# One sorted array of 544 tiles in place of two of 288, in a routed layer of experts

### What does this kernel compute?

```python
xn = layernorm(x)
x1 = xn + scan_block(xn);  a = x1 + dense_ffn(rmsnorm(x1))      # D_FF = 688
scores = sigmoid(xn @ gate_w.T)                                 # 32 experts
tki = top8 of (scores + bias) within the best 4 of 8 groups     # 8 experts for each token
tkw = 2.5 * scores[tki] / sum(scores[tki])
routed = sum over the 8 of tkw * ((silu(xn @ w_gate[e].T) * (xn @ w_up[e].T)) @ w_down[e].T)
shared = (silu(xn @ sh_gate.T) * (xn @ sh_up.T)) @ sh_down.T
out = x + a + routed + shared
```

### Which lines change?

The first half is sorted as before, into tiles 0 to 287: whole pairs, odd whole tiles, and one open tile for each expert. The second half's rows of an expert go first into what the first half left free in that expert's open tile, then into whole pairs at the end of the array, and the rest into single tiles between. The array has 64 x 8 + 32 = 544 tiles, so the loop has 272 pairs in place of 288. Pairs sure to have one expert are 0 to 96 and 191 to 271: 178 in place of 192. The loop now waits for the second half's scatter before it loads pair 112, since open tiles may begin at tile 224. Zeros are written beforehand to 64 and 94 tiles in place of 64 and 64. The first half's gather still starts after 144 pairs; its sums are spread over the loop at 15/16 of a pair for each step in place of 25/24. The table of each tile's expert is made once, for 544 tiles, in group 4, in place of once for each half, in groups 1 and 4.

```diff
-    NTILE = HT * K + E
-    PAIRS = NTILE // 2
-    ALL = HALVES * PAIRS
+    HALF_ROWS = HT * K * P
+    NTILE = NT * K + E
+    ALL = NTILE // 2
     NSLOT = NTILE * P
 
 
-    FULL_TILES = HT * K
-    SAME = FULL_TILES // 2 - E
-    USED = FULL_TILES - E
-    SPAN = NSLOT
+    SAME = -(-(HALF_ROWS - E * (2 * P - 1)) // (2 * P))
+    OWN = -(-(HALF_ROWS - E * (P - 1)) // P)
+    FIRST_HALF = HT * K + E
+    LATE_SAME = -(-(HALF_ROWS - E * P - E * (2 * P - 1)) // (2 * P))
+    LATE_PAIRS_AT = NTILE - 2 * LATE_SAME
...
-    sorted_rows = [nc.dram_tensor(f"sorted_rows{h_}", [SPAN, ROW], F32).ap() for h_ in range(HALVES)]
-    results = [nc.dram_tensor(f"results{h_}", [NSLOT, D], F32).ap() for h_ in range(HALVES)]
...
+    sorted_rows = nc.dram_tensor("sorted_rows", [NSLOT, ROW], F32).ap()
+    results = nc.dram_tensor("results", [NSLOT, D], F32).ap()
...
-            return n % PAIRS < SAME
-
-        def pair_rows(of_halves, n):
-
-            at_row = n % PAIRS * 2 * P
-            return of_halves[n // PAIRS][at_row:at_row + 2 * P, :].rearrange("(s p) w -> p s w", p=P)
+            return n < SAME or n >= ALL - LATE_SAME
+
+        def pair_rows(of_tiles, n):
+
+            return of_tiles[n * 2 * P:(n + 1) * 2 * P, :].rearrange("(s p) w -> p s w", p=P)
+
+        def needs_second_half(n):
+
+            return 2 * n + 1 >= OWN
 
         SUMS = 4
 
         def sum_after(n):
 
-            return [(j // SUMS, j % SUMS) for j in range(HT * SUMS) if PAIRS + 6 + j * 25 // 24 == n]
+            return [(j // SUMS, j % SUMS) for j in range(HT * SUMS) if FIRST_HALF // 2 + 6 + j * 15 // 16 == n]
...
-            for half in range(HALVES):
-                sp.dma_start(sorted_rows[half][USED * P:NSLOT, :]
-                             .rearrange("(t p) w -> p t w", p=P),
-                             pad_row.unsqueeze(1).to_broadcast([P, NTILE - USED, ROW])).then_inc(padded[half], 16)
...
+            for k, (lo, hi) in enumerate(((OWN - 1, FIRST_HALF), (FIRST_HALF, LATE_PAIRS_AT))):
+                sp.dma_start(sorted_rows[lo * P:hi * P, :].rearrange("(t p) w -> p t w", p=P),
+                             pad_row.unsqueeze(1).to_broadcast([P, hi - lo, ROW])).then_inc(padded[k], 16)
+
+            def turn_tile_experts():
+                sp.wait_ge(te_ready, 1)
+                sp.dma_start(te_dram.rearrange("k (p c) -> p k c", c=TE_C), te_u[:, :, :]).then_inc(te_stored, 16)
+                sp.wait_ge(te_stored, 16)
                 for k in range(2):
...
+                    sp.dma_start(te_row[:, k * NTILE:(k + 1) * NTILE], te_dram[k:k + 1, 0:NTILE]
                                  ).then_inc(te_loaded, 16)
...
-                if g == 1:
-                    turn_tile_experts(0)
                 if g == 4:
-                    turn_tile_experts(1)
+                    turn_tile_experts()
                 if g == 5:
                     sp.wait_ge(routing_done, 2)
-                    for half in range(HALVES):
-                        sp.wait_ge(padded[half], 16)
+                    for k in range(2):
+                        sp.wait_ge(padded[k], 16)
...
-                    if m + RING == PAIRS:
+                    if m + RING < ALL and needs_second_half(m + RING) and not needs_second_half(m + RING - 1):
                         scattered_all(sp, 1)
                     if m + RING < ALL:
...
-                            out=sorted_rows[half],
+                            out=sorted_rows[0:(FIRST_HALF if half == 0 else NTILE) * P, :],
                             out_offset=bass.IndirectOffsetOnAxis(ap=slots[:, half * HT + t, k:k + 1], axis=0),
                             in_=rows_of[half][:, t, :], in_offset=None).then_inc(scattered[half][t // PIECE], 16)
...
-                results_stored(pool, PAIRS * (half + 1))
+                results_stored(pool, FIRST_HALF // 2 if half == 0 else ALL)
...
                         pool.indirect_dma_start(
-                            out=gathered_at[place(i)][:, k, :], out_offset=None, in_=results[half],
+                            out=gathered_at[place(i)][:, k, :], out_offset=None,
+                            in_=results[0:(FIRST_HALF if half == 0 else NTILE) * P, :],
                             in_offset=bass.IndirectOffsetOnAxis(ap=slots[:, i, k:k + 1], axis=0)
                         ).then_inc(gathered[place(i)], 16)
...
-            def r_bases():
-
-                do(nc.vector.tensor_copy(full_u, ne))
+            def r_bases(half):
+
+                if half == 0:
+                    do(nc.vector.tensor_copy(full_u, ne))
+                else:
+                    do(tt(left, held, ne, ALU.add))
+                    do(tsc(left, left, -float(P), 0.0, ALU.add, ALU.max))
+                    nc.vector.tensor_copy(full_u, left)
+                    do(tsc(cut, held, -1.0, float(P), ALU.mult, ALU.add))
+                    do(tsc(left, left, float(P - 1), None, ALU.add))
+                    do(nc.vector.tensor_copy(tiles_u, left))
+                    do(tsc(tiles_u, tiles_u, P.bit_length() - 1, None, ALU.logical_shift_right))
+                    nc.vector.tensor_copy(single, tiles_u)
...
+                if half == 0:
+                    bases_first()
+                else:
+                    bases_second()
+
+            def bases_first():
+
+                nc.vector.memset(ones_e, 1.0)
+                nc.vector.tensor_copy(shared_at, expert_u)
                 tt(odd, full, two, ALU.subtract)
-                tsc(cut_part, full, float(P), None, ALU.mult)
+                do(tsc(cut_part, full, float(P), None, ALU.mult))
                 do(nc.vector.tensor_tensor_scan(endt, ones_e, two, 0.0, ALU.mult, ALU.add))
                 do(nc.vector.tensor_tensor_scan(end_odd, ones_e, odd, 0.0, ALU.mult, ALU.add))
+                tt(held, ne, cut_part, ALU.subtract)
                 tt(base, endt, two, ALU.subtract)
                 tsc(cut, two, float(P), None, ALU.mult)
                 do(tsc(end_odd, end_odd, first_odd, None, ALU.add))
-                tt(apart_part, part_at, end_odd, ALU.subtract)
+                do(tsc(shared_at, shared_at, first_shared, None, ALU.add))
                 do(tt(apart, end_odd, odd, ALU.subtract))
                 do(tt(apart, apart, endt, ALU.subtract))
+                do(tt(apart_part, shared_at, end_odd, ALU.subtract))
                 tsc(base, base, float(P), 1.0, ALU.mult, ALU.add)
                 tsc(apart_part, apart_part, float(P), None, ALU.mult)
                 do(tsc(apart, apart, float(P), None, ALU.mult))
...
+            def bases_second():
+
+                tt(single, single, two, ALU.subtract)
+                do(nc.vector.tensor_tensor_scan(sum_two, ones_e, two, 0.0, ALU.mult, ALU.add))
+                do(nc.vector.tensor_tensor_scan(end_single, ones_e, single, 0.0, ALU.mult, ALU.add))
+                tsc(cut_part, two, float(P), None, ALU.mult)
+                tsc(base, shared_at, float(P), 1.0, ALU.mult, ALU.add)
+                do(tsc(end_late, sum_two, late_tiles, float(NTILE), ALU.subtract, ALU.add))
+                do(tsc(end_single, end_single, last_shared, 1.0, ALU.add, ALU.add))
+                tt(cut_part, cut_part, cut, ALU.add)
+                do(tt(base, base, held, ALU.add))
+                tt(apart, end_late, two, ALU.subtract)
+                do(tt(apart_part, end_single, single, ALU.subtract))
+                tt(apart_part, apart_part, end_late, ALU.subtract)
+                do(tt(apart, apart, shared_at, ALU.subtract))
+                tsc(apart_part, apart_part, float(P), None, ALU.mult)
+                do(tsc(apart, apart, float(P), -float(P), ALU.mult, ALU.add))
...
+            def r_tile_experts():
+
+                def count_ended(out, ends):
+                    do(tt(te_cmp, tile_f.unsqueeze(2).to_broadcast([P, TE_C, E]),
+                          ends.unsqueeze(1).to_broadcast([P, TE_C, E]), ALU.is_ge))
+                    do(nc.vector.tensor_reduce(out, te_cmp, AX_X, ALU.add))
+
+                def take_from():
+                    do(tt(te_val, te_val, te_f, ALU.subtract))
+                    do(tt(te_val, te_val, te_from, ALU.mult))
+                    do(tt(te_f, te_f, te_val, ALU.add))
...
+                count_ended(te_f, endt)
+                tsc(te_from, tile_f, first_odd, None, ALU.is_ge)
+                count_ended(te_val, end_odd)
+                take_from()
+                tsc(te_from, tile_f, first_shared, None, ALU.is_ge)
+                do(tsc(te_val, tile_f, first_shared, None, ALU.subtract))
+                take_from()
+                do(tsc(te_from, tile_f, last_shared, None, ALU.is_gt))
+                count_ended(te_val, end_single)
+                do(tsc(te_val, te_val, float(E - 1), None, ALU.min))
+                take_from()
+                do(tsc(te_from, tile_f, late_tiles, float(NTILE), ALU.add, ALU.is_ge))
+                count_ended(te_val, end_late)
+                take_from()
```

(56 more changed lines are left out.)

### What does the profiler show before the change?

One profiled execution on the slowest core, in us unless ns is written; L12 is line 12 of the kernel. 1 busy time (PEld: TensorE's weight loads), 2 busy tenths in 40 slices (PEclk: granted clock), 3 DMA queues, 4 the chain that ended last, 5 costly groups with the idle time before them and its releaser, 6 DMA issues.

```text
span 1817.6 us, 27587 instructions
## 1 busy us (share of the span) xinstructions
PE 1728.4 (95%) x8358; PEld 1277.1 (70%) x8360; DVE 1009.1 (56%) x2896; ACT 652.5 (36%) x1349; POOL 1031.5 (57%) x1042
## 2 busy tenths in 40 slices
PE   7796899799979999999999999999999999999996
PEld 3463565466658888888998888888999766666663
DVE  7588555733324444445554666666777445555555
ACT  6520222122234444444444444444444322222220
POOL 0001777777777777773001766666653277777770
PEclk9797899899989999999999999999999999999998
DMA  5971333236689999997556998999988634433331
GB/s 165 329 239 46 134 139 129 106 128 253 228 283 291 298 292 299 294 295 236 175 176 198 298 288 272 285 281 278 280 267 260 206 116 123 123 111 110 109 110 34
DMA packets 264216, 376.42 MB, mean 207 GB/s; under 512 B 29972, under 2 KB 228744, under 8 KB 263816
## 3 DMA queue, kind: packets, MB, share of 16 engines
q1 hardware_dynamic: 214776, 231.96, 40.9%
q0 software_dynamic: 49152, 142.67, 23.6%
q10 hardware_dynamic: 144, 0.03, 0.0%
HBM read 190.52 MB, written 184.03 MB: 206 GB/s over the span
## 4 chain that ended last, share of the span: by engine, by line
PE 74%; POOL 14%; issue 5%; DVE 4%; DMA 1%; ACT 1%; SPq 0%; DVEq 0%; POOLq 0%
PE ps L1351 29%; POOL sorted_rows L552 14%; PE ps L1365 14%; PE ps L1264 11%; PE ps L1339 7%; PE ps L1281 6%; PE ps L1184 2%; PE ps L1177 1%; PE ps L1217 1%; PE ps L1246 1%; PE ps L1233 1%; PE ps L1256 1%; DMA big<-in_x 1%; DMA parts<-arena 1%; DVE big L1014 1%
## 5 line engine op out<-in xcount | busy, mean ns | idle before, releaser
L563 POOL DMA_INDIRECT xe<-results,slots x384 | 388.0, 1010 | 379.9 <-DMA results<-arena 198.6
L1351 PE MATMUL ps<-arena 128*128 128x256 f32 (+1 forms) x3072 | 577.2, 336 | 11.4 <-DVE arena L1105 10.7
L1351 PEld LDWEIGHTS ps<-arena 128*128 128x128 f32 x3072 | 456.4, 191 | 105.0 <-ACT arena L681 64.4
L552 POOL DMA_INDIRECT sorted_rows<-big,slots x256 | 260.5, 1018 | 246.1 <-DVEq L873 168.3
L1105 DVE COPY arena<-big 128x512 f32 x384 | 160.0, 438 | 351.1 <-PE ps L1351 326.4
L1365 PE MATMUL ps<-big,arena 128*128 x1152 | 296.6, 380 | 0.3 <-DVE arena L1113 0.3
L552 POOL DMA_INDIRECT sorted_rows<-xe,slots x256 | 249.0, 973 | 78.0 <-issue 78.0
L1264 PE MATMUL ps<-arena,w 128*128 128x512 f32 x640 | 289.4, 595 | 0.0
L654 ACT ACTIVATE arena<-ps 128x512 f32<-128x512 f32 (+1 forms) x128 | 76.3, 596 | 565.4 <-PE ps L1264 521.4
L994 DVE TENSOR_TENSOR arena<-arena,ps 128x512 f32<-128x512 f32 (+1 forms) x128 | 88.0, 688 | 314.8 <-ACT arena L654 313.3
L686 ACT ACTIVATE arena<-ps 128x256 f32<-128x256 f32 x288 | 110.3, 383 | 381.9 <-PE ps L1351 381.9
(11 more groups left out here) (185 smaller groups left out, 1390.3 us busy)
## 6 DMA issues: line engine op xcount, KB each, us to landing
arena<-sorted_rows SPq DMA_DIRECT2D x288, 288.0 KB, 3.8
results<-arena SPq DMA_DIRECT2D x288, 256.0 KB, 3.7
sorted_rows<-big SPq DMA_DIRECT2D x2, 9216.0 KB, 48.4
big<-in_x SPq DMA_DIRECT2D x32, 512.0 KB, 4.7
xe<-results,slots POOLq DMA_INDIRECT x384, 3.9
out<-xe SPq DMA_DIRECT2D x48, 128.0 KB, 3.8
big<-in_wexp SPq DMA_DIRECT2D x1, 5632.0 KB, 20.4
parts<-arena SPq DMA_DIRECT2D x9, 512.0 KB, 3.3
```

The lines of the kernel that those rows point to most:

```text
L552: pool.indirect_dma_start(out=sorted_rows[half], out_offset=bass.IndirectOffsetOnAxis(ap=slots[:, half * HT + t, k:k + 1], axis=0), in_=ro ...
L563: pool.indirect_dma_start(out=gathered_at[place(i)][:, k, :], out_offset=None, in_=results[half], in_offset=bass.IndirectOffsetOnAxis(ap=s ...
L1351: last = mm(ps[:, 2 + n % 2, (2 * u + s) * P:(2 * u + end) * P], wgu[n % 2][:, s, at_w:at_w + INNER], rT[n % 2][:, (2 * c + s) * P:(2 * c ...
```

### How long did it take before?

| what | value |
|---|---|
| median of three runs | 1818.65 us (1818.15 to 1820.66) |
| profiled execution, span on the chip | 1817.6 us |
| mean granted clock of TensorE, share of full speed | 0.973 |
| PE busy | 1728.4 us, 95% |
| POOL busy | 1031.5 us, 57% |
| DVE busy | 1009.1 us, 56% |
| chain that ended last: PE | 74% of the span |
| chain that ended last: POOL scatter (L552) | 14% of the span |

### What happened to the run time?

| kernel | median | runs | range |
|---|---|---|---|
| before | 1819.66 us | 4 | 1818.15 to 1820.86 us |
| changed | 1774.34 us | 4 | 1773.21 to 1775.07 us |

What follows compares the result with a forecast made beforehand. PE was taken to set the expert loop's pace, busy for all but 0.9 of 905 us. 1818.65 - 50.2 for 16 pairs + 0.5 for steps before the loop = 1769 us, range 1764 to 1775 us.

Steps and rivals of the forecast that it cites:

- sixteen turns of a loop that PE paces: Expert loop: 14 pairs of one expert at 3.13 us and two others, 6.4 us, go; 50.2 us less in all.
- The earlier wait: Loop's wait for the second half's scatter: last issue ends at 836.8 us, pair 112 asked for at about 867; no wait.
- The sums closer together: First half's gather beside the loop: 256 issues, 337 us, fit in about 380 us until its last sum, with less to spare.
- the forecast's way to end slower: Sums come ahead of gathers and DVE holds every pair: 1.7 us lost on each of 32 tiles gives 1823 us; slower 0.02.
- The step that was given a size without a working: Before the loop: larger writing of zeros and added DVE steps, given 0 to 2 us; the sum took 0.5 us.
- the groups after the loop only shift: After the expert loop: groups keep their work and their order, so they only shift; no cost given.

### Why was the prediction right?

The forecast was 1769 us, between 1764 and 1775; 1774.3 us was measured, 0.7 us inside the upper end. The forecast gain was 49.7 us, the measured one 45.3 us (95% interval 43.9 to 48.6), and 48.4 us (45.9 to 51.7) when both kernels were run again on another occasion.

**The main cause was named: sixteen turns of a loop that PE paces.** One array of 544 tiles needs 272 pairs, two of 288 needed 288. The forecast took 3.13 us for a pair of one expert and 3.18 us for another, 50.2 us in all. In the trace after, a pair takes 3.12 and 3.17 us, none more than 3.18 us, with PE busy without a gap between them, and from the first down products to the last pair's the loop takes 847.9 us in place of 897.8 us: 49.9 us. When the changed kernel was given 16 repeated pairs, that stretch took 897.8 us again, and the kernel took 1822.5 us, 49.6 us more than without them on the same chip and within 0.2% of the kernel before. So the gain is those turns, and at equal turns the changed kernel is 1.2 us slower (95% interval from 0.5 us faster to 3.1 us slower). The rival reading, that the loop goes by its transfers (the DMA engines are 0.91 busy in long stretches) and gained by moving 16 pairs less, fell: with the loads and stores of 16 pairs added as plain copies and none of the computing, the kernel took 1774.6 us, 1.7 us more, in which the intervals overlap.

**The earlier wait costs nothing, as forecast.** The loop now waits for the second half's scatter before it loads pair 112. That load was expected at 867 us, after the scatter's last issue at 836.8 us. It was asked for at 870.1 us, the issue ended at 836.8 us, and the pairs around it kept their 3.17 us.

**The sums closer together were a risk that did not come in the changed kernel, but the margin is thin.** The first half's gather of 32 tiles was to fit beside the loop, with less to spare than before; the forecast's way to end slower was that DVE, waiting in line for a gather, holds a pair. In the changed kernel the gather fitted: POOL's waiting for free places fell from 73.0 to 37.9 us, and no pair was held. But in a second trace of it one sum waited 0.6 us for its gather, and with the transfers of 16 pairs added one sum waited 2.5 us and held a pair for 1.4 us. The mechanism that the forecast named is there; its size here was nothing.

**The step that was given a size without a working: 0 to 2 us for the larger writing of zeros and the added DVE steps, and nothing else.** The sum allowed 0.5 us. The first pair of traces shows 3.9 us, in the three parts below. The medians do not show that the term was over 2 us: with the 16 turns given back, the changed kernel was 1.2 us slower than the kernel before, and in the second set of runs the gain was 1.6 us short of the 50.0 us of turns. What the traces do show is where the time can go.

- The loop started 2.6 us later. The larger writing of zeros explains little of it: it landed at 138.8 us in place of 124.8 us, and groups 0 to 3 of the dense part, which end after it, ended 0.1 to 0.5 us later than before (in a second trace of the changed kernel up to 2.0 us earlier). DVE's base computation for the second half (the first tile of each expert in the array) has a share: it sits between groups 3 and 4, and DVE's first product of group 4 stands behind it. To that product it took 3.9 us before and 5.4 us after; from the end of group 3 to the end of group 4 the time rose from 65.9 to 67.7 us, in four traces with the changed front part alike. The forecast treated these steps as work before the loop with room around it, while the dense groups had none there. With that computation done twice group 4 took 5.2 us longer still, but the loop began only 1.8 us later, as the store that it waits for came 3.5 us later and took 1.4 us less, and the kernel took 2.8 us more, in which the intervals overlap. How much of the 2.6 us is the steps' doing stays open: the loop began at 528.0 us in the one trace before and at 529.1 to 531.3 us in four traces with the changed front part, in one of which group 7, the last of the dense part ahead of the loop, ended no later than before (516.4 against 516.3 us) and the store that the loop waits for took 11.7 us in place of 9.5.
- The loop's first turn took 0.5 us more; between two traces of the changed kernel it differs by 2.0 us, as told below, so this is no effect of the change that is shown.
- The loop's end took 0.8 us more, 0.6 us of it because the sums now end so late that a store of a summed tile stands before the load that the next stage waits for. The forecast said that the groups after the loop only shift; they do, by 46.1 us each in these traces, but their start had got a new neighbour. In the kernel with the 16 repeated pairs, where the sums end earlier, these 0.8 us were gone.

The times of groups 3 and 4 can be read off their last step in DVE's timeline, before and then after:

```profile
309.68 1.29 DVE L1001 TENSOR_TENSOR arena<-arena,ps 128x512 f32<-128x512 f32 x2 [3.21 <-PE ps L1281]
...
375.58 1.28 DVE L1001 TENSOR_TENSOR arena<-arena,ps 128x512 f32<-128x512 f32 x2 [3.21 <-PE ps L1281]
```

```profile
310.12 1.29 DVE L1044 TENSOR_TENSOR arena<-arena,ps 128x512 f32<-128x512 f32 x2 [3.21 <-PE ps L1324]
...
377.81 1.28 DVE L1044 TENSOR_TENSOR arena<-arena,ps 128x512 f32<-128x512 f32 x2 [3.21 <-PE ps L1324]
```

The added steps are small, and their cost is in the number of those that wait for each other. The Trainium skill, in the page "VectorE: DVE Perf Modes", section "The TRN2 errata — SBUF-src ops pay a fixed extra latency per instruction", gives (N+151)/0.96 ns for an f32 tensor_tensor add, measured there at 512 and 2048 columns; an estimate from it for N = 32 is 191 ns. The trace agrees: a tensor_tensor (a subtraction) of 32 columns on line 870 of the changed kernel took 0.19 us. Steps that wait for each other began 0.21 to 0.22 us apart in the trace, and 0.09 us apart where the second does not wait for the first, as can be read off the changed kernel's timeline of DVE (start, length, line, operation; the first three wait for each other, the last two do not):

```profile
318.78 0.18 DVE L834 TENSOR_SCALAR big<-big 128x32 f32<-128x32 f32 x1
319.00 0.18 DVE L835 CAST big<-big 128x32 uint32<-128x32 f32 x1
319.22 0.18 DVE L836 TENSOR_SCALAR big<-big 128x32 uint32<-128x32 uint32 x1
...
320.50 0.19 DVE L870 TENSOR_TENSOR big<-big 128x32 f32<-128x32 f32 x1
...
321.12 0.18 DVE L873 TENSOR_SCALAR big<-big 128x32 f32<-128x32 f32 x1
321.21 0.17 DVE L874 TENSOR_SCALAR big<-big 128x32 f32<-128x32 f32 x1
```

So a chain's cost can be counted from the diff: 18 steps that are waited for in place of 11 are seven more, and at 0.21 to 0.22 us each they are the 1.5 us.

### What carries over to other kernels?

In a loop in which one engine is never idle, the gain of fewer turns is the turns times that engine's pace: 16 times 3.12 us here. A busy share of 0.9 on the DMA engines was no objection, as PE showed no gaps. Padding that each group keeps for itself is worth merging: the open tiles are paid once for each expert, not once for each expert and half. Small dependent steps between two stages are to be counted one by one, and a faster loop's side work is to be checked where the loop ends, for what then stands in the queue ahead of the next stage.

### What did the runs show of the hardware that was not expected?

The loop begins at half the clock, and stays there for a time that differs between two traces of the same kernel. PE is idle for 10.7 us before it in the first of them and for 12.5 us in the second, while the loop's first transfers land. The windows from 530 us on, first of the changed kernel, then of the same kernel run again (start and end, length, busy time and count of PE, PEld, DVE, ACT and POOL, then granted clock, DMA share, GB/s):

```profile
530.00:535.00 5.00, 4.41 (x12) 3.38 (x12) 1.41 (x7) 0.39 (x1) 3.83 (x4) 0.50 0.51 177
535.00:540.00 5.00, 4.31 (x22) 3.48 (x22) 1.78 (x8) 2.05 (x4) 3.87 (x4) 0.99 0.61 187
```

```profile
530.00:535.00 5.00, 4.46 (x12) 3.41 (x12) 1.41 (x8) 0.39 (x1) 3.78 (x5) 0.50 0.53 176
535.00:540.00 5.00, 4.31 (x12) 3.34 (x12) 0.56 (x2) 0.95 (x2) 3.78 (x5) 0.50 0.52 172
```

A granted clock of 0.50 is 1.2 of 2.4 GHz. Both begin the loop at 530.5 to 530.6 us; the one is back at full clock for nearly all of the window from 535 us, the other only from 540 us. From the first product to the first down products it took 7.7 us in the one and 9.8 us in the other, so two microseconds of a difference between two single traces may be this alone.
